# A recommender forward pass on one core: moving weight splits, tile spreads and outputs between early chunks

## What was changed

In the tables, the x transposes of chunks 4 to 6 come earlier and those of chunks 8 and 9 later; tile 1 is spread at (2, 3) instead of (3, 0) and tile 2 at (6, 4) instead of (5, 3); the outputs of pair 0 are placed evenly from chunk 3.8 to 10.4, where five of them stood at the end of chunk 3; the splits of W2 and W3 go to chunks 4 to 6.

```diff
-    late = {2: (0, 2), 3: (1, 0), 4: (3, 3), 5: (3, 6), 6: (4, 1)}
+    late = {2: (0, 2), 3: (1, 0), 4: (3, 0), 5: (3, 3), 6: (4, 0), 8: (6, 5), 9: (7, 1)}
...
-        early = {0: (1, 0), 1: (3, 4)}
+        early = {0: (1, 0), 1: (3, 2), 2: (7, 2)}
...
-    for i, (first, last) in enumerate(((4.0, 10.4), (10.6, 18.2), (18.4, 25.9), (26.3, 31.6))):
+    work = sum(cost[n] for n, m in OUTS) + 2 * pause
+    for i, (first, last) in enumerate(((3.8, 10.4), (10.6, 18.2), (18.4, 25.9), (26.3, 31.6))):
         at = 0
-        ahead = 5 if i == 0 else 0
-        work = sum(cost[n] for n, m in OUTS[ahead:]) + 2 * pause
-        for o, (n, m) in enumerate(OUTS):
-            if o < ahead:
-                jobs[3, KT - 1].append(("out", i, n, m))
-                continue
+        for n, m in OUTS:
...
-SPREAD = {(3, 0) if t == 1 else (4 * t - 3, 3): t for t in range(1, NT)}
-HIGHS = {(0, 4): [(1, 2)], (0, 6): [(1, 3)], (1, 3): [(2, 0)], (1, 6): [(2, 1)],
-         (2, 3): [(2, 2)], (2, 6): [(2, 3)], (3, 0): [(3, 0)]}
-LOWS = {(3, 0): [(1, 2), (1, 3), (2, 0), (2, 1)], (3, 4): [(2, 2), (2, 3), (3, 0)]}
+SPREAD = {{1: (2, 3), 2: (6, 4)}.get(t, (4 * t - 3, 3)): t for t in range(1, NT)}
+HIGHS = {(0, 4): [(1, 2)], (0, 6): [(1, 3)], (4, 1): [(2, 0)], (4, 2): [(2, 1)],
+         (4, 4): [(2, 2)], (4, 6): [(2, 3)], (5, 1): [(3, 0)]}
+LOWS = {(3, 0): [(1, 2), (1, 3)], (5, 0): [(2, 0)], (5, 2): [(2, 1)], (5, 3): [(2, 2)], (5, 5): [(2, 3)], (6, 0): [(3, 0)]}
```

```diff
+                    if n == JOIN and k in (4, 5, 6):
+                        round_high(n + 1, n + 1, {4: "s", 5: 1, 6: 2}[k])
                     if (n, k) in SPREAD:
-                        spread_x(SPREAD[n, k], 0, DG)
-                        spread_dnn(SPREAD[n, k])
-                        if n != JOIN:
-                            spread_x(SPREAD[n, k], DG, D - DG)
+                        t = SPREAD[n, k]
+                        spread_x(t, 0, DG)
+                        if t > 1:
+                            spread_dnn(t)
+                            spread_x(t, DG, D - DG)
...
-                    if n == JOIN and k == KT - 1:
-                        copy_sum(n)
-                    if n == JOIN and k == 5:
-                        spread_x(1, DG, D - DG)
...
-                        if n == JOIN and kind == "out" and which[1:] in ([1, 3], [1, 4]):
-                            round_high(n + 1, n + 1, 0 if which[2] == 3 else "s")
...
-                if n == JOIN:
-                    round_high(n + 1, n + 1, 1)
-                    round_high(n + 1, n + 1, 2)
-                else:
-                    copy_sum(n)
+                    if n == JOIN and k == 0:
+                        spread_dnn(1)
+                        spread_x(1, DG, D - DG)
+                    if n == JOIN and k == 3:
+                        round_high(n + 1, n + 1, 0)
+                copy_sum(n)
```

```diff
                 if n == JOIN:
-                    for k in range(KT - 1):
+                    for k in range(3):
                         between(n, k)
-                    chunk_sum(n)
                     multiply(n + 1, n + 1, 0)
...
-                if n + 2 < NC and n + 1 != JOIN:
+                if n + 2 < NC and n + 1 != JOIN and n != JOIN:
                     multiply(n + 2, n + 2, 0)
-                if n != JOIN:
-                    chunk_sum(n)
-                    between(n, 6)
+                chunk_sum(n)
+                if n == JOIN:
+                    multiply(n + 2, n + 2, 0)
+                between(n, 6)
```

More of the change, by code:

```diff
@@ L852, in between @@
                         dnn_sum(which[0])
-                if n == JOIN and k == 3:
+                if n == JOIN and k == 1:
                     linear_sum(1)
@@ L860, in between @@
                     dense_parts(t)
-                if k == 5 and n % NG == 1 and NG < n < NC - NG:
+                if k == 5 and n % NG == 1 and NG < n < NC - NG and n > 5:
                     linear_sum(n // NG + 1)
+                if n == 6 and k == 5:
+                    linear_sum(2)
                 if (n, k) in LOWS:
@@ L875, in _ @@
                     multiply(n + 1, n + 1, "s")
-                between(n, KT - 1 if n == JOIN else 0)
+                if n != JOIN:
+                    between(n, 0)
                 if n + 1 < NC:
@@ L886, in _ @@
                     multiply(n + 1, n + 1, 2)
-                if n != JOIN:
-                    between(n, 3)
+                between(n, 3)
                 if n + 1 < NC:
                     subtract(n + 1, n + 1, 1)
-                if n != JOIN:
-                    between(n, 4)
+                between(n, 4)
                 if n + 1 < NC:
                     subtract(n + 1, n + 1, 2)
-                if n != JOIN:
-                    between(n, 5)
-                if n + 2 < NC and n + 1 != JOIN:
+                between(n, 5)
+                if n + 2 < NC and n + 1 != JOIN and n != JOIN:
                     multiply(n + 2, n + 2, 0)
-                if n != JOIN:
-                    chunk_sum(n)
-                    between(n, 6)
+                chunk_sum(n)
+                if n == JOIN:
+                    multiply(n + 2, n + 2, 0)
+                between(n, 6)
             dve.wait_ge(aff, 4)
```

## What the kernel has to compute

```python
linear_logits = dense_x @ dense_W + dense_b + lin_emb[fld, discrete_x].sum(axis=1)
x_embeds = emb_W[fld, discrete_x]
h = jnp.concatenate([x_embeds.reshape(x_embeds.shape[0], -1), dense_x], axis=1)
h = jax.nn.relu(_bn_eval(h @ W1 + b1, bn1_g, bn1_b))
...
dnn_logits = h @ Wout + bout
x0 = jnp.concatenate([x_embeds, dense_x[:, :, None] * dense_proj], axis=1)
xj = x0
p_list = []
for W in (cin_W0, cin_W1, cin_W2):
    cin_out = jnp.einsum('bcd,bnd,fcn->bfd', xj, x0, W)
    p_list.append(cin_out.sum(axis=-1))
    xj = cin_out
cin_logits = jnp.concatenate(p_list, axis=1) @ cin_out_W + cin_out_b
return linear_logits + dnn_logits + cin_logits
```

## Baseline

| | before |
|---|---|
| time, median of 3 runs | 490.39 us (489.8 to 493.65) |
| the profiled execution's own time / its span | 492.02 us / 490.2 us |
| TensorE (PE) busy | 462.0 us, 94% |
| VectorE (DVE) busy | 363.3 us, 74% |
| ScalarE (ACT) busy | 243.9 us, 50% |
| GpSimd (POOL) busy | 254.6 us, 52% |
| chain that ended last | PE 78%, DVE 8%, DMA 5%, ACT 4%, issue 4% |

### Profiler output for the unedited kernel

The page is one execution under the profiler, slowest core; times in us unless marked ns, Lnnn a source line. Parts: engine busy times, 40 slices in busy tenths (PEclk is TensorE's granted clock), DMA queues, the critical chain, the costliest instruction groups (busy, mean ns, idle before and its releaser), DMA issues.

```text
span 490.2 us, 6670 instructions
## 1 busy us (share of the span) xinstructions
PE 462.0 (94%) x2505; PEld 400.3 (82%) x2505; DVE 363.3 (74%) x431; ACT 243.9 (50%) x359; POOL 254.6 (52%) x213
## 2 busy tenths in 40 slices
PE   1998998899699999999999999999999999999996
PEld 1997876777588888888888888888888878888985
DVE  4368899896777879686777878687676978677551
ACT  1068666545634575454644575455544475544320
POOL 5777888888888887888888708781000000000000
PEclk9999999999899999999999999999999999999999
DMA  8993551444454455445445434454433342334000
GB/s 308 315 303 68 160 157 20 137 116 140 134 130 118 111 148 120 123 106 122 107 97 132 128 124 130 97 133 118 128 109 93 105 140 89 112 89 140 21 0 2
DMA packets 37079, 60.41 MB, mean 123 GB/s; under 512 B 7058, under 2 KB 10770, under 8 KB 37047
## 3 DMA queue, kind: packets, MB, share of 16 engines
q1 hardware_dynamic: 30391, 58.16, 37.8%
q0 software_dynamic: 6656, 1.82, 6.1%
HBM read 55.00 MB, written 4.96 MB: 122 GB/s over the span
## 4 chain that ended last, share of the span: by engine, by line
PE 78%; DVE 8%; DMA 5%; ACT 4%; issue 4%; SPq 1%; DVEq 0%; ACTq 0%
PE psA L416 8%; PE psA L415 8%; PE psB L420 8%; PE psB L417 8%; PE psB L425 8%; PE psA L424 8%; PE psO L444 6%; PE psO L447 6%; PE psO L446 6%; DVE Qb L767 3%; PE psX L393 2%; DMA R<-XD 2%; PE psA L369 2%; PE psB L369 2%; DMA w2raw<-in_w2c 2%
## 5 line engine op out<-in xcount | busy, mean ns | idle before, releaser
L347 POOL DMA_INDIRECT E<-in_table,idx x208 | 254.2, 1222 | 78.6 <-issue 62.7
L773 DVE TENSOR_TENSOR QLb<-Qb,QHb 117x1024 fp32r<-117x1024 f32 x95 | 115.8, 1226 | 22.9 <-ACT QHb L581 22.4
L581 ACT CAST QHb<-Qb 117x1024 fp32r<-117x1024 f32 x95 | 99.9, 1051 | 65.4 <-DVE Qb L767 63.9
L767 DVE TENSOR_TENSOR Qb<-R,S 117x1024 f32<-117x1024 f32 x93 | 113.4, 1220 | 25.4 <-PE psB L425 20.8
L415 PE MATMUL psA<-QHb,AH 117*128 117x512 f32 x192 | 76.3, 397 | 4.6 <-ACT QHb L581 3.7
L424 PE MATMUL psA<-QLb,AH 117*128 117x512 f32 x192 | 75.5, 393 | 0.1
L416 PE MATMUL psA<-QHb,AL 117*128 117x512 f32 x192 | 75.2, 392 | 0.0
L425 PE MATMUL psB<-QLb,BH 117*128 117x512 f32 x192 | 75.1, 391 | 0.0
L420 PE MATMUL psB<-QHb,BL 117*128 117x512 f32 x192 | 75.0, 390 | 0.0
L417 PE MATMUL psB<-QHb,BH 117*128 117x512 f32 x192 | 74.9, 390 | 0.0
L587 ACT ACTIVATE A<-psO,shift,scale 128x256 f32<-128x256 f32 x56 | 31.4, 563 | 59.6 <-PE psO L447 57.5
(11 more groups left out here) (143 smaller groups left out, 756.1 us busy)
## 6 DMA issues: line engine op xcount, KB each, us to landing
R<-XD SPq DMA_DIRECT2D x93, 234.0 KB
S<-XD SPq DMA_DIRECT2D x62, 234.0 KB
XD<-X SPq DMA_DIRECT2D x31, 156.0 KB
R<-XD SPq DMA_DIRECT2D x62, 78.0 KB
E<-in_table,idx POOLq DMA_INDIRECT x208
w1raw<-in_w1c SPq DMA_DIRECT2D x3, 832.0 KB, 12.2
d1raw<-in_W SPq DMA_DIRECT2D x1, 2048.0 KB, 22.8
d2raw<-in_W SPq DMA_DIRECT2D x1, 2048.0 KB, 27.7
```

What stands on the lines that cost most here:

```text
L347: pool.indirect_dma_start(E[p][:, ND + f, :], None, table, bass.IndirectOffsetOnAxis(ap=idx[:, t, f:f + 1], axis=0), element_offset=f * V ...
L581: copy(grouped(c, g, QHb, QHs)[:, :, :], grouped(c, g, Qb, Qs)[:, :, :]).then_inc(qh_done, 1)
L767: tt(grouped(c, g, Qb, Qs)[:, :, :], R[u][:, :].rearrange("p (a x) -> p a x", a=1).broadcast_to([KR, w, CW]), S[c % 2][:, 0:w, :], ALU.mul ...
L773: tt(grouped(c, g, QLb, QLs)[:, :, :], grouped(c, g, Qb, Qs)[:, :, :], grouped(c, g, QHb, QHs)[:, :, :].bitcast(fp32), ALU.subtract).then_ ...
```

## Expected

TensorE was taken to set the end, its idle time adding to the time. 10.2 us idle plus 1.75 clock minus 6.9 new waits gains about 5 us: 490.4 becomes 485.8 us with a little lost, range 482.5 to 489.5.

## Timing with the edit

Run time went up by 1.6%.

The changed kernel takes 498.75 us (median of 4 runs, 498.25 to 500.08), the kernel of before 490.73 us in the same comparison: a ratio of 1.0165, 95% interval 1.0127 to 1.0202. It is slower, by 8 us. The profiled execution of after took 500.08 us, with a span of 498.0 us.

A forecast was written before the change was run, and what follows sets the result against it.

The forecast's parts named there:

- TensorE's idle time and its clock: Between 75 and 150 us: 10.2 us idle, and an estimated 1.75 us more for the clock at 0.93.
- its gaps around chunk 3: TensorE's idle time around chunk 3, where the next chunk cannot be rounded ahead: 10.2 us between 75 and 150 us.
- The four new waits that it listed: Chunk 4's earlier transpose 1.5 us, chunk 5's 0.9, start of chunk 4 2, outputs in chunk 4 awaiting activations 2.5.
- the 4.9 us wait on tile 2's copy EX: Said to hang behind chunk 6's multiply, which came only at 120.03 us; expected to go.
- the clock dip: Clock of 0.93 in the last 25 us before 150 us, estimated at 1.75 us; expected to go.
- The prediction's way to a slower end: ScalarE's in-order queue in chunks 4 and 5, with five weight casts, holds TensorE 14 us or more: about 496 us; chance 0.07.
- chunk 6's x copied before ScalarE waits for chunk 5's products: Chunk 6's multiply had stood 3.25 us waiting for its factor DMA; the earlier copy was to help end that.
- six vector subtractions of W2 and W3: Taken out of chunk 3, ahead of chunk 4's first multiply at 94.86 us; 1.2 us each.
- the prediction's sum: New waits for chunk 4's and 5's transposes and in chunk 4: 1.5, 0.9, 2 and 2.5 us, together 6.9 us.

## Afterwards

### Why the prediction was wrong

The prediction was 485.8 us, with 482.5 to 489.5 as its range; the kernel takes 498.75 us.

What held: that TensorE's idle time and its clock, added up, give the time (they are 8.3 us more than before, the span 7.8 us), and that its gaps around chunk 3 would shift rather than close. Chunk 4 begins at 91.33 us with one output (a block of the MLP) behind chunk 3, before at 97.29 us with five; four outputs are about 5.3 us of TensorE's work, so only 0.7 us was won there. The four new waits that it listed came, at 1.4, 0.2, 1.6 and 1.8 us against 1.5, 0.9, 2 and 2.5 us: 5.0 us instead of 6.9 us.

The step that failed is that the 4.9 us wait on tile 2's copy EX, which ScalarE's spread of the tile writes and TensorE transposes, "should go, with the clock dip". The change moves the spread of tile 2 from chunk 5, step 3, to chunk 6, step 4, written (5, 3) and (6, 4), and the transposes of chunks 8 and 9 with it; the prediction gave the move no price, and the waits that it counted end in chunk 4. The wait came back as 4.4 us at (6, 5), and more behind it.

The main cause is that late move, by two effects. With spread and transposes put back, and all the rest of the change kept, the kernel takes 489.14 us, 0.39% less than before: the whole loss, 1.65%, hangs on this move.

- The x of chunks 8 and 9 is copied too late, and that is the larger part. (After its transpose ScalarE copies a chunk's x to X; DMA writes X out and reads it back as the factors that VectorE multiplies.) The copies stand on ScalarE behind the roundings for chunks 7 and 8, and from the copy to the arrival of the factors takes about 9 us (142.88 to 151.8 us). VectorE waits 12.06 us for chunk 8's factors, its lead over TensorE is used up, and TensorE waits 1.8 us for chunk 9's copy and 2.4 us for the next tile's EX later on. With the spread alone put back and the transposes left late the kernel is still 0.89% slower than before. With the spread left late and only chunk 9's copy moved ahead of chunk 8's roundings it is 0.86% slower instead of 1.65%; the one trace of that kernel, of its slowest execution, does not show where this gain comes from.
- The spread stands behind a rounding for chunk 7, which waits for VectorE, whose queue in chunks 5 and 6 now holds the five subtractions for W2 and W3. Without these five (a kernel that leaves the low parts out) the wait for EX at (6, 5) goes and the kernel takes 493.52 us, 0.44% more than before. The move made on the kernel of before, whose subtractions lie in chunk 3, costs 0.2%, within its interval of zero: there the 4.9 us wait went, and waits of 2.5 us for X and 2.2 us for EX came in its place.

The half clock adds to both. The granted clock was 0.86 in 125 to 150 us and 0.97 in 150 to 200 us, after waits of 4.4 and 2.4 us; with the earlier half-clock stretch at 104 us that is an estimate of 6.75 us, against 1.75 us before, of which the move's two dips are 5.0 us. The prediction had the dip go; it came three times instead of once.

Three smaller readings were wrong too. The prediction's way to a slower end named ScalarE's queue of weight casts in chunks 4 and 5, at 496 us. The size was near by luck, as the place and the queue were others: TensorE's 1.8 us wait in chunk 4 ended at 104.25 us, before the first of the five casts began at 105.71 us, and TensorE's next wait is the one at (6, 5). The prediction had chunk 6's x copied before ScalarE waits for chunk 5's products; that copy came at 103.15 us, behind chunk 5's first rounding, for which ScalarE had stood 4.67 us, though TensorE had made the transpose at 93.73 us. And it counted six vector subtractions of W2 and W3 taken out of chunk 3, where the change moves five, 5.7 us of VectorE's time; chunk 4's first multiply did come 6 us earlier.

Even with spread and transposes put back the rest of the change gains 0.39%, against the 0.9% that the prediction's 485.8 us means. The 4.9 us wait on EX, which stands at (5, 5) in that kernel, shrinks to 1.3 us, and TensorE idles 6.2 us between 75 and 150 us, close to the 6.9 us of the prediction's sum. But a new wait of 1.8 us in chunk 4, for an activation that stands on ScalarE behind chunk 5's first rounding, is followed by the half clock (0.65 in 103 to 107 us), so the dip is moved and not removed. What that wait alone costs was not tried.

### What to carry to other kernels

In a pipeline of in-order queues, price every entry that moves later by its whole way to the consumer: what stands before it on its own engine, what that waits for, and the round trip behind it (here 9 us from ScalarE's copy to the arrival of the factors). Moving work from one engine's early stretch to a later one can delay a third engine's copy that stands behind its results. And end the sum where the lead is back in full, not where the change's headline gain is.

### What the runs showed of the hardware

The length of a wait alone did not decide whether the clock fell. After a wait of 1.79 us that ended at 104.25 us the granted clock was 0.57 in 104 to 108 us, and output matmuls started 0.21 us apart instead of 0.12 us, so the lower of the two levels, 1.2 instead of 2.4 GHz, held there for most of it. The same wait, of 1.78 to 1.82 us, was followed by 0.63 to 0.67 over 4 us in three of the other kernels. But in the changed kernel itself a wait of 1.80 us that ended at 158.33 us left it at 1.00, and in the kernel of before with tile 2's spread and transposes late a wait of 2.19 us that ended at 182.54 us did too.

The write of chunk 8's x to memory took 2.05 us until its readers could be issued. The Trainium skill, "DMA: Bandwidth & Descriptors", section "Anatomy of one DMA — SWDGE (gpsimd) path", puts the fixed cost of a transfer that GpSimd issues at about 2.0 us, mostly the confirmation that the last byte has landed; with the time to move the bytes that the section adds, an estimate for these 156 KB is 2.4 us. This transfer, issued by SyncE and not by GpSimd, took 0.3 us less than that estimate. In a busier stretch of the kernel of before (DMA share 0.42 in 100 to 125 us, here 0.21 in 125 to 150 us) the same step took 3.34 us for chunk 6, and the read of S that followed here took 5.5 us, so the round trip is to be taken from the trace.
